# Channels on partitions from the value stage to the output: x1 stored twice, and a scan without transposes

**Profiler page.** One profiled execution on the slowest core, in us unless ns is written; L12 is line 12 of the kernel. 1 busy time (PEld: TensorE's weight loads), 2 busy tenths in 40 slices (PEclk: granted clock), 3 DMA queues, 4 the chain that ended last, 5 costly groups with the idle time before them and its releaser, 6 DMA issues. The chain is left out here.

```text
span 8037.3 us, 109573 instructions
## 1 busy us (share of the span) xinstructions
PE 7355.9 (92%) x37064; PEld 4605.2 (57%) x37064; DVE 6605.2 (82%) x5873; ACT 3665.0 (46%) x5822; POOL 225.8 (3%) x287
## 2 busy tenths in 40 slices
PE   0069999999799999997999999999889999899999
PEld 0035555555455555553667776677656666566666
DVE  6779999999699999996999999999734444477777
ACT  0035555555455555554333333333244444455554
POOL 0000000000000000000000000000001111000000
PEclk9999999999899999998999999999899999999999
DMA  9931111111111111112555555555355555577777
GB/s 233 236 81 32 31 31 31 31 31 24 33 32 31 32 38 31 31 23 65 139 143 145 157 149 155 147 145 156 107 169 188 188 188 188 204 282 283 284 283 262
DMA packets 487228, 1012.41 MB, mean 126 GB/s; under 512 B 18480, under 2 KB 349584, under 8 KB 462576
## 3 DMA queue, kind: packets, MB, share of 16 engines
q1 hardware_dynamic: 444144, 810.06, 35.8%
q0 software_dynamic: 43008, 201.34, 7.2%
HBM read 708.56 MB, written 302.78 MB: 126 GB/s over the span
## 5 line engine op out<-in xcount | busy, mean ns | idle before, releaser
L529 DVE SCALAR_TENSOR_TENSOR acc<-y,v,acc 128x2048 f32<-128x2048 f32 x1344 | 3051.0, 2343 | 139.4 <-ACT acc L457 70.7
L952 DVE SCALAR_TENSOR_TENSOR acc<-y,v,acc 128x2048 f32<-128x2048 f32 x736 | 1706.1, 2342 | 53.5 <-ACT acc L873 39.1
L340 PE MATMUL y_ps<-x_in,wfold 96*128 96x512 f32 x3072 | 1459.0, 600 | 11.5 <-issue 7.1
L387 PE MATMUL tap_ps<-y,diag 128*128 128x512 f32 x2560 | 1112.0, 593 | 0.4
L387 PEld LDWEIGHTS tap_ps<-y,diag 128*128 128x128 f32 x2560 | 479.1, 189 | 587.8 <-issue 584.1
L438 ACT ACTIVATE y<-y_ps,bias_y 128x512 f32<-128x512 f32 x768 | 526.6, 686 | 606.3 <-PE y_ps L340 606.3
L340 PEld LDWEIGHTS y_ps<-x_in,wfold 96*128 96x128 f32 x3072 | 534.0, 191 | 435.2 <-issue 428.9
L866 ACT ACTIVATE sq<-res 128x384 f32<-128x384 f32 x512 | 268.0, 523 | 900.4 <-DVE res L927 703.9
L457 ACT ACTIVATE acc<-tap_ps,v 128x512 f32<-128x512 f32 x512 | 351.6, 687 | 704.3 <-PE tap_ps L387 704.3
L354 PEld LDWEIGHTS t_ps<-sel,acc 128*128 128x128 f32 x3072 | 388.7, 142 | 454.9 <-issue 353.3
L1356 DVE TENSOR_TENSOR h_h<-h_wide_ps,h_u 128x516 f32<-128x516 f32 x256 | 178.1, 696 | 497.7 <-PE h_wide_ps L1283 497.7
(11 more groups left out here) (183 smaller groups left out, 9386.8 us busy)
## 6 DMA issues: line engine op xcount, KB each, us to landing
x_in<-x_cm SPq DMA_DIRECT2D x192, 768.0 KB, 10.4
x_in<-x_cm SPq DMA_DIRECT2D x64, 1536.0 KB, 8.9
res<-x_px SPq DMA_DIRECT2D x128, 768.0 KB, 6.7
x_d<-res SPq DMA_DIRECT2D x128, 768.0 KB, 4.6
h_x<-x_d SPq DMA_DIRECT2D x64, 1536.0 KB, 6.9
part_d<-h_o POOLq DMA_DIRECT2D x128, 768.0 KB, 6.1
w_x<-x_d SPq DMA_DIRECT2D x64, 1536.0 KB, 7.9
w_o<-part_d SPq DMA_DIRECT2D x128, 768.0 KB, 5.8
```

Of the source, the lines that this page charges most:

```text
L340: ins = nc.tensor.matmul(dst[:, 0:n], wfold[:, k, 128 * j:128 * j + 128], xt[:, k, u * 512:u * 512 + n], start=(k == 0), stop=(k == 1))
L387: ins = nc.tensor.matmul(tap_ps[u % 2][:, :], diag[:, pe_taps.index((j, (dy, dx))), :], yview(y[s][j], dy, dx, q * UR, UR), start=(n == 0) ...
L529: nc.vector.scalar_tensor_tensor(a, yview(y[s][j], dy, dx, 0, R), v128[:, j, tap:tap + 1], a, ALU.mult, ALU.add).then_inc(s_dw, 1)
L952: nc.vector.scalar_tensor_tensor(a, y[s][j][:, dy:dy + R, dx:dx + W], v128[:, 3 if j < 2 else 4, tap:tap + 1], a, ALU.mult, ALU.add, accum ...
```

**Old kernel.**

| what | before |
|---|---|
| time, median of 3 | 8027.09 us (8016.45 to 8027.8) |
| span of the profiled execution | 8037.3 us |
| TensorE matmul busy | 7355.9 us (92%) |
| VectorE busy | 6605.2 us (82%) |
| ScalarE busy | 3665.0 us (46%) |
| moved by DMA | 1012.41 MB in 487228 packets, mean 126 GB/s |

**Task.**

```python
x = x + attention_block(_gn(x))       # layer 0: 1x1 conv to q, k, v, 3x3 depthwise conv,
                                      # channel attention in 4 heads, 1x1 conv w_out
# layer 1, on x1 = the result above, (B, H, W, C) = (2, 256, 256, 192):
def s6_scan(x, A, Bv, Cv, Dv, res_scale):      # x: [N, L, C]
    def step(h, xt):
        h = jnp.matmul(h, A) + Bv * xt
        y = Cv * h + (Dv + res_scale) * xt
        return (h, y)
    ...
g = _gn(x1)
y_h  = s6_scan(g along H, one lane per image column)
y_v  = s6_scan(g along W, one lane per image row)
diag, anti = s6_scan(the two diagonals of g)
x = x1 + y_h + y_v + diag_map + anti_map
```

**Modification.** The value stage keeps channels on partitions to the end. The host gives x in three-tile layouts, `x_v` for the projection and `x_res` for the residual. The projection contracts over 128 and 64 partitions with new weights, and all three tiles of a block of 512 pixels are projected together. The second product has 512 pixels as moving columns and leaves x1 with channels on partitions. VectorE adds the residual in 12 instructions of 512 columns for each chunk, with the result in runs of 8 columns of the image, and ScalarE makes the sums and the sums of squares of x1 in six passes over 128x2048 with an accumulated output. x1 is stored twice: `x1_h` in the order of chunks, and `x1_w` in blocks of 8 image columns, in runs of 8 x 8 pixels.

The scans have no transposes. ScalarE makes `u` straight from the loaded tile, for 8 steps at once, VectorE adds the product in place, and `z` is made for 4 steps at a time. In the scan along H the diagonals come from the loaded tiles and are added to `z` before it is stored, where the kernel before had a stage of its own on either side. `part_d` is stored by tiles of 16 rows, in runs of 16 x 8 pixels. In the scan along W loads, `part_d` and `out` are contiguous per partition, while the views of `xt` and `z` have a stride of 8 elements. The small coefficient stage works on the three tiles too, and the arrays of the attention are freed before the value stage. The statistics and the q and k stages are as before.

Of the diff, the added lines of the core (the removed ones are in the functions printed above):

```diff
+                def store(c, s):
+                    sp.wait_ge(s_x1, NY * (c + 1))
+                    sp.dma_start(x1_h[bass.ds(c, 1), :, :, :].rearrange("a p j n -> (a p) j n"), res[s][:, :, :]).then_inc(s_store[s], 16)
+                    for j in range(NT):
+                        sp.dma_start(x1_w[:, :, j, bass.ds(R * c, R), :].rearrange("b p h w -> p b (h w)"),
+                                     res[s][:, j, :].rearrange("p (b n) -> p b n", b=WB)).then_inc(s_store[s], 16)
...
+                def project(xt, px, n, freed):
+
+
+                    freed(0)
+                    nc.tensor.matmul(y_ps[:, 0, 0:n], wm[:, 0, 0:128], xt[:, 0, px], start=True, stop=False, skip_group_check=True)
+                    freed(1)
+                    nc.tensor.matmul(y_ps[:, 1, 0:n], wm[:, 1, 0:128], xt[:, 1, px], start=True, stop=False, skip_group_check=True)
+                    for b in range(B):
+                        half = slice(64 * b, 64 * b + 64)
+                        nc.tensor.matmul(y_ps[:, b, 0:n], ws[half, 0:128], xt[half, 2, px], start=False, stop=True,
+                                         skip_group_check=True).then_inc(s_y, 1)
+                    freed(2)
+                    for b in range(B):
+                        nc.tensor.matmul(y_ps[64 * b:64 * b + 64, 2, 0:n], wm[:, b, 128:C], xt[:, b, px], start=True, stop=False,
+                                         skip_group_check=True)
+                    nc.tensor.matmul(y_ps[:, 2, 0:n], wbd[:, :], xt[:, 2, px], start=False, stop=True,
+                                     skip_group_check=True).then_inc(s_y, 1)
+
+                def project_block(c, n):
+                    h, q = n // HU, n % HU
+                    project(x_half[h], slice(512 * q, 512 * q + 512), 512, lambda j: pe.wait_ge(s_yev, NY * c + NT * n + j + 1))
+
+                def mix_block(c, s, n, first):
+                    px = slice(512 * n, 512 * n + 512)
+
+                    def freed(j):
+                        if not (first and n == 0):
+                            pe.wait_ge(s_x1, NY * c + NT * (n - 1) + j + 1)
+                    for b in range(B):
+                        freed(b)
+                        nc.tensor.matmul(mix_ps[:, b, :], mix_m[:, b, 0:128], acc[s][b][:, px], start=True, stop=False,
+                                         skip_group_check=True)
+                    for b in range(B):
+                        half = slice(64 * b, 64 * b + 64)
+                        nc.tensor.matmul(mix_ps[:, b, :], mix_s[half, 0:128], acc[s][2][half, px], start=False, stop=True,
+                                         skip_group_check=True).then_inc(s_mix, 1)
+                    freed(2)
+                    for b in range(B):
+                        nc.tensor.matmul(mix_ps[64 * b:64 * b + 64, 2, :], mix_m[:, b, 128:C], acc[s][b][:, px], start=True, stop=False,
+                                         skip_group_check=True)
+                    nc.tensor.matmul(mix_ps[:, 2, :], mix_bd[:, :], acc[s][2][:, px], start=False, stop=True,
+                                     skip_group_check=True).then_inc(s_mix, 1)
...
+                def sums(c, s, j):
+
+                    act.wait_ge(s_x1, NY * (c + 1))
+                    act.wait_ge(s_st, 2 * (NT * c + j))
+                    nc.scalar.activation(junk[:, :], res[s][:, j, :], ACT.Identity, accum_out=x1_sum[:, j, bass.ds(c, 1)]).then_inc(s_st, 1)
+                    act.wait_ge(s_st, 2 * (NT * c + j) + 1)
+                    nc.scalar.activation(junk[:, :], res[s][:, j, :], ACT.Square, accum_out=x1_sq[:, j, bass.ds(c, 1)]).then_inc(s_st, 1)
...
+                def add_residual(c, s, n):
+
+                    for j in range(NT):
+                        dve.wait_ge(s_mix, NY * c + NT * n + j + 1)
+                        if n == 0 and j == 0:
+                            dve.wait_ge(s_res[s], 16 * ((c - s) // 2 + 1) if isinstance(c, int) else (c - s) * 8 + 16)
+                        x = res[s][:, j, :].rearrange("p (b r w) -> p b r w", b=WB, r=R)[:, :, UR * n:UR * n + UR, :].rearrange("p b r w -> p r b w")
+                        nc.vector.tensor_tensor(x, mix_ps[:, j, :].rearrange("p (r b w) -> p r b w", r=UR, b=WB), x, ALU.add).then_inc(s_x1, 1)
...
+def scan_step(nc, pe, n, wide_ps, shared_ps, amat, lanes, N, s_h_wide, s_h_shared, s_mm_wide, s_mm_shared):
+
+
+    if not (isinstance(n, int) and n == 1):
+        pe.wait_ge(s_h_wide, n - 1)
+    for b in range(B):
+        nc.tensor.matmul(wide_ps[:, b, 0:N], amat[:, 0, :], lanes(b), start=True, stop=False, skip_group_check=True)
+    if not (isinstance(n, int) and n == 1):
+        pe.wait_ge(s_h_shared, n - 1)
+    for b in range(B):
+        rows = slice(LO * b, LO * b + LO)
+        ins = nc.tensor.matmul(wide_ps[:, b, 0:N], amat[rows, 1, :], lanes(2)[rows], start=False, stop=True, skip_group_check=True)
+    ins.then_inc(s_mm_wide, 1)
+    nc.tensor.matmul(shared_ps[:, 0:N], amat[:, 2, :], lanes(2), start=True, stop=False, skip_group_check=True)
+    for b in range(B):
+        rows = slice(LO * b, LO * b + LO)
+        ins = nc.tensor.matmul(shared_ps[rows, 0:N], amat[:, 3, 0:LO], lanes(b), start=False, stop=True, skip_group_check=True)
+    ins.then_inc(s_mm_shared, 1)
+
...
+        xt = [sb(ctx, f"h_x{s}", [128, NT, WB, T * T]) for s in range(2)]
+        uh = [sb(ctx, f"h_uh{s}", [128, NT, NB, T, T]) for s in range(2)]
+        z = [sb(ctx, f"h_z{s}", [128, NT, WB, 2 * T * T]) for s in range(2)]
+        dd = [sb(ctx, f"h_dd{s}", [128, NT, T, 2]) for s in range(2)]
+        dz = sb(ctx, "h_dz", [128, NT, T, 2])
+        wide_ps = pb(ctx, "h_wide_ps", [128, B, 512])
+        shared_ps = pb(ctx, "h_shared_ps", [128, 512])
...
+                    for k in range(2):
+                        tile = 2 * i + k
+                        pool.wait_ge(s_fix, 2 * 2 * (tile + 1))
+                        for j in range(NT):
+                            pool.dma_start(part_d[:, :, j, bass.ds(2 * T * tile, 2 * T), :].rearrange("b p h w -> p b (h w)"),
+                                           z[k][:, j, :, :]).then_inc(s_store[k], 16)
...
+                        diagonals = ((xt[s][:, :, bass.ds(g, 1), 0:T * T:T + 1], 0),
+                                     (xt[s][:, :, bass.ds(WB - 1 - k - BODY * i, 1), T - 1:T * T - 1:T - 1], 1))
+                        for j in range(NT):
+                            for pixels, d in diagonals:
+                                nc.scalar.activation(uh[s][:, j, WB, :, d], pixels[:, j, 0, :], ACT.Identity,
+                                                     scale=co["u_mul"][:, j:j + 1], bias=co["u_add"][:, j:j + 1])
+                                nc.scalar.activation(dd[s][:, j, :, d], pixels[:, j, 0, :], ACT.Identity,
+                                                     scale=co["d_mul"][:, j:j + 1], bias=co["d_add"][:, j:j + 1])
+                            nc.scalar.activation(uh[s][:, j, 0:WB, :, :].rearrange("p b t w -> p (b t w)"),
+                                                 xt[s][:, j, :, :].rearrange("p b n -> p (b n)"), ACT.Identity,
+                                                 scale=co["u_mul"][:, j:j + 1], bias=co["u_add"][:, j:j + 1]).then_inc(s_u, 1)
+                        if k % 2 == 0 and not first:
+                            act.wait_ge(s_store[k // 2], 16 * NT * i)
+                        for j in range(NT):
+                            nc.scalar.activation(z[k // 2][:, j, :, T * T * s:T * T * s + T * T], xt[s][:, j, :, :], ACT.Identity,
+                                                 scale=co["e_mul"][:, j:j + 1], bias=co["e_add"][:, j:j + 1]).then_inc(s_e, 1)
...
+                def states(g, k, t):
+                    n = T * g + t
+                    dve.wait_ge(s_mm_wide, n)
+                    if t == 0:
+                        dve.wait_ge(s_u, NT * (g + 1))
+                    h = uh[k % 2][:, 0:2, :, t, :]
+                    nc.vector.tensor_tensor(h, wide_ps[:, :, 0:N].rearrange("p a (b w) -> p a b w", w=T), h, ALU.add).then_inc(s_h_wide, 1)
+                    dve.wait_ge(s_mm_shared, n)
+                    h = uh[k % 2][:, 2, :, t, :]
+                    nc.vector.tensor_tensor(h, shared_ps[:, 0:N].rearrange("p (b w) -> p b w", w=T), h, ALU.add).then_inc(s_h_shared, 1)
+
+                def make_z(g, k, half, j):
+
+                    rows = T // 2
+                    dve.wait_ge(s_h_wide if j < 2 else s_h_shared, T * g + rows * half + rows - 1)
+                    dve.wait_ge(s_e, NT * g + j + 1)
+                    at = T * T * (k % 2) + T * rows * half
+                    dst = z[k // 2][:, j, :, at:at + T * rows]
+                    src = uh[k % 2][:, j, 0:WB, rows * half:rows * half + rows, :].rearrange("p b t w -> p b (t w)")
+                    nc.vector.scalar_tensor_tensor(dst, src, v_scan[:, j, V_CV:V_CV + 1], dst, ALU.mult, ALU.add).then_inc(s_z, 1)
...
+                def diagonals(g, k, last_block):
```

(196 more changed lines are left out.)

914 lines of the change are left out of this document (312 added, 602 removed).

**After the run.**

| what | before | after |
|---|---|---|
| time, median | 8027.44 us (8016.45 to 8029.55, 4 runs) | 7322.88 us (7301.55 to 7345.22, 4 runs) |
| span of the profiled execution | 8037.3 us | 7299.9 us |
| TensorE matmul busy | 7355.9 us (92%) | 6300.2 us (86%) |
| VectorE busy | 6605.2 us (82%) | 6490.1 us (89%) |
| ScalarE busy | 3665.0 us (46%) | 3624.0 us (50%) |

What follows compares the result with a forecast made beforehand. TensorE paced both scans; afterwards DMA would bound the scan along W, and VectorE the value stage. From 8027.44 us, 470 us off the scans, some 30 for diagonals and 0 to 40 in the value stage gave 7520 us, range 7330 to 7790.

Steps and rivals of the forecast that it cites:

- That 590: Both scans: transposes, 1.15 us of a 3.95 us step, leave all 512 steps and 2.80 us stays; 590 us.
- DMA as the limit along W: Scan along W: 302 MB at about 363 GB/s need at least 830 us, so DMA bounds it at 830 to 1000 us.
- the value stage as VectorE's alone: Value stage: VectorE is busy for 1529 of 1600 us, nearly all taps, which stay; 0 to 40 us less.
- the strongest way to a slower kernel: Value stage and scans: 256 byte runs cost like packets three times the size or more, strided views double work; 8250 us.
- the strided views: Scan along W: feared to double VectorE's and ScalarE's work, as part of the slower case of 8250 us.
- the stages for the diagonals: Stages beside the scan along H: the diagonals that go were to save some 30 us.

**Why the prediction was right in its direction and short in its size.**

**The main cause of the gain is that the transposes left TensorE in the two scans.** TensorE was busy for 946 of 950 us along H and 900 of 900 along W, and a step held 12 transposes on average behind its products. Without them the scan along H went from 1066.0 to 757.3 us, the scan along W from 1062.0 to 777.1 us, 594 of the 705 us that the kernel won. With 12 transposes of a constant put back into every step, with no other work and nobody waiting for them, the scans took 1091.7 and 1063.2 us and the whole 7939.5 instead of 7322.9 us (one run). The prediction named this cause and put it at 590 us, from one step of the scan along W: 3.95 us, of which the last 1.15 us are transposes and the other 2.80 us stay.

**That 590 came out at 594 is luck: two terms were too low.** Steps of 3.95 and 4.39 us take turns in the kernel before, with 10 and 14 transposes; the mean from first to last step is 4.16 us, and the prediction had read a short one. The transposes of the long step before it last from 7401.51 to the next product at 7403.09, 1.58 us:

```profile
7401.51 1.09 PE L1252 MATMUL w_x_ps<-sel,w_x 128*128 128x128 f32 x8
...
7402.43 0.82 PE L1264 MATMUL w_o_ps<-sel,w_z 128*128 128x128 f32 x6
```

At the mean of the two, 1.37 us, 512 steps are 700 us. Nor do 2.80 us stay: the step after is 777.1/254 = 3.06 us along W and 757.3/254 = 2.98 us along H. 0.10 us of that goes with a hand-over that the transposes had covered: the weight load of the first product now waits for the new state in 253 of 255 steps. That product's four matmuls go from a mean of 380 to 406 ns, and back to 381 with the transposes put back (kernel before, kernel after, kernel after with 12 transposes a step):

```profile
L1277 PE MATMUL w_wide_ps<-w_h,amat 128*128 128x256 f32 x1024 | 264.0, 380 | 0.0
```

```profile
L1033 PE MATMUL w_wide_ps<-w_uh,amat 128*128 128x256 f32 x1020 | 289.4, 406 | 76.9 <-ACT w_uh L1282 50.9
```

```profile
L1033 PE MATMUL w_wide_ps<-w_uh,amat 128*128 128x256 f32 x1020 | 263.4, 381 | 50.0 <-ACT w_uh L1288 50.0
```

The rest is `z` along W (below), and along H it fits the products' 264 columns for the 256 of the step that was read.

**The step that failed first: DMA as the limit along W.** The prediction divided 283 GB/s by a DMA share of 0.78, took 363 GB/s for the most that can be moved, and so put the scan along W at 830 to 1000 us and the two scans at 1700, a gain of 470 us where 590 had come out of the step. The scan along W took 799 us to the end of the span, moving 381 GB/s, and the scan along H 764, 1563 together. With the partial result loaded for only the first four groups, a third of the bytes less, the length along W stayed at 777.0 us between first and last step; with `z` written without a stride, 394 GB/s were moved. So the share is no fixed scale: 283 GB/s at 0.78 give 363, but 381 at 0.95 give 401. The packets differ, 4 to 6 KB on average before and 22 KB after; that they are the reason was not tried. A share of 0.95 was no sign of a limit either. The Trainium skill ("DMA: Bandwidth & Descriptors", Specifications) gives about 358 GB/s as a core's limit to HBM. The same page says under "Measured" that this is about what each core gets when both cores of an HBM domain are streaming. This program uses one core, and its 381 and 394 GB/s over hundreds of microseconds, loads and stores of HBM together, don't agree with 358 as a limit for it.

**What limits along W is TensorE's products, and VectorE's strided `z` adds 36 us.** `z` takes 2086 ns along W, where the tensor is walked at a stride of 8 elements, and 1276 ns along H, where it isn't, for the same 128x1024. In six of eight steps one of them stands between the last state and the next, and in about two of three of these TensorE waits 0.2 us for the state that it pushed. With `z` written without the stride, it took 1276 ns along W too, the scan lost 36 of its 777 us, and TensorE had no gap. The prediction had named the stride but given it no price of its own. The Trainium skill ("Advanced Engine Details and Errata", SBUF Cachelines) says that at least two accesses to the same 16 byte line are needed for full rate, and the trace agrees in kind: a stride of 32 bytes made this instruction 1.63 times as long.

```profile
L1306 DVE SCALAR_TENSOR_TENSOR w_z<-w_uh,v_scan,w_z 128x1024 f32<-128x1024 f32 x192 | 400.4, 2086 | 0.0
...
L1172 DVE SCALAR_TENSOR_TENSOR h_z<-h_uh,v_scan,h_z 128x1024 f32<-128x1024 f32 x192 | 244.7, 1276 | 0.0
```

**The step that failed second: the value stage as VectorE's alone.** The prediction saw VectorE busy for 1529 of 1600 us and allowed 0 to 40 us. The stage won 115.5 us, from 2028.1 to 1912.6. In the same stretch TensorE was busy for 1600 of 1600 us. Of VectorE's missing 71 us, 57 were waits for TensorE's product and 11 for an eviction by ScalarE that itself waits for TensorE. The kernel before with 3072 of its 4096 one-column matmuls for the sums of squares left out, and VectorE's instructions as they were, had a stage of 1926.7 us: 101.4 of the 115.5 us. The change moves the sums to ScalarE and makes the products 512 columns wide, so TensorE has 3401 matmuls in the stretch for 8533. In the groups of the kernel before and after, VectorE's wait for the product goes from 89.4 to about 15 us:

```profile
L927 DVE TENSOR_TENSOR res<-mix_ps,res 128x384 f32<-128x384 f32 x512 | 282.2, 551 | 92.4 <-PE mix_ps L780 89.4
```

```profile
L941 DVE TENSOR_TENSOR res<-mix_ps,res 128x512 f32<-128x512 f32 x384 | 241.3, 684 | 15.0 <-PE mix_ps L808 11.8 <-PE mix_ps L814 3.1
```

The 14 us that are left are of the size of what VectorE's own work loses: 512 additions of 550 ns became 384 of 685 ns, an estimate of 19 us, and its accumulated outputs went too. That part was not tried.

**What was right beside the cause:** the scan along H was put at 750 to 850 us and took 764 us with its end. The second store of x1 in runs of 256 bytes, the strongest way to a slower kernel, was paid by no one: the DMA share in the value stage rose from 0.55 to 0.60, and VectorE had no gap. Of the strided views, feared beside it, ScalarE's did double (2080 to 4111 ns), but TensorE had no gap beside them once `z` was unstrided.

**What was wrong and small:** 30 us were expected from the stages for the diagonals. From the last residual to the first step along H it is 51.4 us before and 54.3 us after; from the last step along H to the first along W 35.9 and 53.2 us. What went was replaced: the first step along W now waits for a tile of 3072 KB and for three ScalarE passes over 128x2048 at a stride, one after the other, 21.8 us, where it waited 9.0 us for a smaller tile and its transposes. The chains between the scans in order of time, of the kernel before and after:

```profile
6949.23 6.15 DMA w_x<-x_d
6955.42 2.82 PE w_x_ps L1252 x12
```

```profile
6479.49 9.78 DMA w_x<-x_w
6489.30 11.98 ACT w_uh L1282 x3
6501.32 2.08 PE w_wide_ps L1033 x4
```

The sum of the errors, against the likeliest value, which was 197 us too high: the scans won 594 us for 470, 124 more; the value stage 115 for some 20, 95 more; between and behind the stages 24 us came on where 30 should have gone, 54 less. That is 165 us. The other 32 are the rounding of the sum to 7520 (13 us) and 20 us ahead of the value stage that the profiles can't tell from its scatter. The time fell 7 us out of the range; two of the four runs lie in it.

**What to carry to other kernels.**

When one engine is busy for all of a stretch, price the stretch by what the change takes off that engine, as far down as the next engine's own work: here VectorE was at 96%, the missing 4% were 90 us of the stage, and most of the gain was there. Before pricing a step of a loop, look whether the steps are alike; here every other one had four transposes more. Before calling a stage bound by DMA, ask with which transfers its share was seen; here a third fewer bytes changed nothing at a share of 0.95. In a recurrence, put other work of the engine that closes the loop into pieces that are shorter than the slack, and unstrided where they can be.

**What the runs showed of the hardware that was not expected.**

- DMA moved 381 GB/s over 700 us and 394 GB/s over 690 us, with loads on one queue and stores on another, in transfers that are contiguous for each partition.
- A float32 instruction on VectorE with one operand and the output at a stride of 8 elements took 2086 ns for 1276; a ScalarE pass with its input at that stride took 4111 ns, and without it 2080 ns.
- The first stage, which only loads x and takes its statistics, ended at different times without any change to its work: the first projection of q and k began at 468.9 us in the profile before, at 436.9 in the kernel before with fewer matmuls in a later stage, at 423.7 in the profile after and at 435.9 to 440.8 in the three experiments on it. Its DMA share is 1.02 in the profiles before and after, at 235 and 266 GB/s. Why it differs stays open; parts of a difference of two profiles that lie there say nothing of the change.
- VectorE's taps had a median of 2347 ns in the profile after and of 2444 to 2454 ns in the experiments on it, while the stage had the same length within 0.2 us (1912.6 to 1912.8). The recorded length of one instruction moved, the pace didn't. The records overlap: with `z` along W unstrided, 736 taps of 2451 ns and 384 additions of 788 ns are 2106 us in a stage of 1912.8, so neither they nor a busy share of 100% tell the work of VectorE.
